# Where layer 0's bias is added and the gate weights are prepared, and where the combines stand

**Profiler page.** One profiled execution on the slowest core, in us unless ns is written; L12 is line 12 of the kernel. 1 busy time (PEld: TensorE's weight loads), 2 busy tenths in 40 slices (PEclk: granted clock), 3 DMA queues, 4 the chain that ended last, 5 costly groups with the idle time before them and its releaser, 6 DMA issues.

```text
span 450.6 us, 6372 instructions
## 1 busy us (share of the span) xinstructions
PE 422.6 (94%) x2294; PEld 203.0 (45%) x2294; DVE 303.2 (67%) x808; ACT 207.1 (46%) x349; POOL 119.4 (27%) x155
## 2 busy tenths in 40 slices
PE   5299799999999999999999999999999999999991
PEld 1034234443444434455555455555444444445471
DVE  3575959775867596556746537768758666567873
ACT  2277567767776687617544434344312212021200
POOL 8112613211510020014211212343333343401111
PEclk9779999999999999999999999999999999999997
DMA  8999999999999992001100110000000010100000
GB/s 115 152 168 108 107 107 108 107 113 111 107 109 112 110 108 37 0 1 23 25 12 13 23 25 1 2 0 1 1 1 12 13 23 14 29 20 25 12 25 23
DMA packets 24894, 23.70 MB, mean 53 GB/s; under 512 B 14368, under 2 KB 16288, under 8 KB 24864
## 3 DMA queue, kind: packets, MB, share of 16 engines
q0 software_dynamic: 9360, 16.78, 37.2%
q1 hardware_dynamic: 15216, 6.33, 5.8%
q10 hardware_dynamic: 288, 0.20, 0.2%
HBM read 69.44 MB, written 1.05 MB: 156 GB/s over the span
## 4 chain that ended last, share of the span: by engine, by line
PE 80%; DVE 9%; DMA 3%; issue 2%; POOL 2%; ACT 2%; POOLq 0%; DVEq 0%
PE Y L924 42%; PE both L837 17%; PE Y L816 8%; PE Y L828 3%; PE both L795 2%; PE both L798 2%; DMA xrow<-in_xrow 2%; PE both L790 2%; PE both L844 2%; DVE work L559 2%; DMA adjT<-in_adjT 1%; POOL rstd L242 1%; PE both L802 1%; ACT wgt L358 1%; DVE work L491 1%
## 5 line engine op out<-in xcount | busy, mean ns | idle before, releaser
L924 PE MATMUL Y<-adjT,S 128*128 128x512 fp8e4 (+1 forms) x1056 | 232.9, 373 | 0.5 <-POOL S L257 0.5
L924 PEld LDWEIGHTS Y<-adjT,S 128*128 128x128 f16 x1056 | 101.6, 98 | 109.8 <-POOL S L257 1.5
L358 ACT ACTIVATE wgt<-both 128x512 int16<-128x512 f32 x192 | 114.0, 597 | 45.5 <-PE both L837 38.1
L242 POOL TENSOR_TENSOR rstd<-stat,mhalf 128x4 f32<-128x4 f32 (+2 forms) x29 | 37.6, 1295 | 175.8 <-DVE stat L464 175.8
L837 PE MATMUL both<-adjT,fix 128*128 128x512 fp8e4 x192 | 74.1, 386 | 1.5 <-DMA adjT<-in_adjT 0.7
L837 PE MATMUL both<-adjT,tri 128*128 128x512 fp8e4 x192 | 74.8, 389 | 0.0
L816 PE MATMUL Y<-wgt,S 128*128 128x512 bf16 x192 | 74.1, 386 | 0.0
L485 DVE SCALAR_TENSOR_TENSOR work<-Y,yT 64x512 f32<-64x512 f32 x30 | 20.8, 694 | 57.2 <-ACT yT L320 56.8
L320 ACT ACTIVATE yT<-Y 64x512 f32<-64x512 f32 x30 | 17.6, 587 | 86.8 <-PE Y L924 59.6
L270 POOL DMA_DIRECT2D adjT<-in_adjT x63 | 33.8, 551 | 66.7 <-DMA adjT<-in_adjT 66.7
L559 DVE SCALAR_TENSOR_TENSOR work<-work,adjT 128x1024 int16<-128x1024 int16 x32 | 42.9, 1361 | 0.0
(11 more groups left out here) (115 smaller groups left out, 385.3 us busy)
## 6 DMA issues: line engine op xcount, KB each, us to landing
adjT<-in_adjT POOLq DMA_DIRECT2D x63, 256.0 KB, 39.7
out_rows<-xrow SPq DMA_DIRECT2D x7, 128.0 KB, 1.9
xrow<-in_xrow SPq DMA_DIRECT2D x1, 640.0 KB, 8.3
hrow<-in_w_gates SPq DMA_DIRECT2D x1, 512.0 KB, 13.4
biases<-in_biases SPq DMA_DIRECT2D x1, 416.0 KB, 7.6
x<-S SPq DMA_TRANSPOSE x24, 2.4
xrow<-in_xrow SPq DMA_DIRECT2D x1, 256.0 KB, 4.6
adjT<-in_adjT POOLq DMA_DIRECT2D x2, 128.0 KB, 6.4
```

The source lines that it names most:

```text
L242: nc.gpsimd.tensor_tensor(rstd[:, 0:blocks], stat[:, 2, 0:blocks], mhalf[:, 0:blocks], ALU.pow)\
L358: nc.scalar.activation(wgt[:, c, tiles % 2, :], V[c][:, :], ACT.Relu).then_inc(w_ready[c], 1)
L924: mm = nc.tensor.matmul(bank(layer, g)[:, 0:nb * P], S[layer % 2][:, jb, :], cols[:, jb, :], start=(jb == 0), stop=(jb == JB - 1), skip_gr ...
```

**Old kernel.**

- time, median of 3 runs: 452.27 us (451.43 to 452.58)
- profiled execution: 452.59 us, its span 450.6 us
- mean granted clock of TensorE: 0.977
- TensorE busy: 422.6 us (94%)
- VectorE busy: 303.2 us (67%)
- ScalarE busy: 207.1 us (46%)
- GpSimd busy: 119.4 us (27%)
- load of all gate weights, issue to landing: 512 KB, 13.4 us
- load of the biases, issue to landing: 416 KB, 7.6 us

**Reference program.**

```python
mask = (adj != 0).astype(support.dtype)           # layer 0
rank = jnp.cumsum(mask, axis=1)
deg = rank[:, -1:]
k = jnp.minimum(deg, float(MAX_NEIGH))
pos = rank - (deg - k)
w = mask * jnp.where(pos > 0, DECAY ** (k - pos), 0.0)
out = w @ support + bias                          # support = x @ weight
...
def _ggc(x, adj, W, wih, whh, bih, bhh):          # twice, with relu behind each
    m = adj @ (x @ W)
    gi = m @ wih.T + bih
    gh = x @ whh.T + bhh
    ...
...
out = a_norm @ g_data @ W                         # a_norm: adj + eye, scaled by degree
...
neigh = jnp.matmul(adj, features) / deg
data = jnp.concatenate([features, neigh], axis=-1)
return jnp.matmul(data, W.T)
...
x = _layernorm(x + _L0_gnn_ref(x, adj, L0_gnn_weight, L0_gnn_bias), axis=-1)
```

**Modification.**

- SyncE loads layer 0's bias by itself behind the first part of the rows; the other biases and the gate weights are loaded once the last load of the first quarter has landed, the gate weights into the second half of `x16` instead of `hrow`.
- The add of layer 0's bias to all rows moves from GpSimd (between its load issues) to VectorE, ahead of the first masked sum.
- The gate weights, their product on TensorE and the scaling of the gate biases move from the first quarter to the second (`gate_weights`, and slot 20 of quarter 1 on TensorE).
- In layers 1 to 4 most combines stand one to four products later than they did.

```diff
@@ -107,7 +107,7 @@
         eye8 = sb("eye8", [P, P], FP8)
         w_y = sb("w_y", [P, 4 * D])
 
-        gate_pack = hrow[:, 0:JB // 2, :].rearrange("p b d -> p (b d)")
+        gate_pack = x16[:, N // 2:N].bitcast(F32)
         w_h, w_i = [gate_pack[:, 6 * D * i:6 * D * (i + 1)].rearrange("p (l c) -> p l c", l=2) for i in range(2)]
         w_m = gate_pack[:, 12 * D:16 * D].rearrange("p (l c) -> p l c", l=2)
 
@@ -140,6 +140,7 @@
         load = [sem(f"load{i}") for i in range(NLOAD)]
         first_tile = sem("first_tile")
         w_y_in = sem("w_y_in")
+        bias0_in = sem("bias0_in")
         biases_in = sem("biases_in")
         gate_in = sem("gate_in")
         gate_prod = sem("gate_prod")
@@ -216,9 +217,12 @@
                 if i == 2:
                     sp.wait_ge(first_tile, 16)
                 sp.dma_start(xrow[:, lo * B:hi * B, :], a["xrow"][:, lo * B:hi * B, :]).then_inc(x_in[i], 16)
+                if i == 0:
+                    sp.dma_start(bias0, a["biases"][:, 0:D].to_broadcast([P, D])).then_inc(bias0_in, 16)
             sp.wait_ge(load[3], 16)
-            sp.dma_start(biases[:, :], a["biases"].to_broadcast([P, 13 * D])).then_inc(biases_in, 16)
             sp.dma_start(w_y[:, :], a["w_y"]).then_inc(w_y_in, 16)
+            sp.wait_ge(load[NLOAD - 1], 16)
+            sp.dma_start(biases[:, D:13 * D], a["biases"][:, D:13 * D].to_broadcast([P, 12 * D])).then_inc(biases_in, 16)
             sp.dma_start(gate_pack, a["w_gates"]).then_inc(gate_in, 16)
             for layer in TURNS:
                 for g in range(G):
@@ -268,12 +272,6 @@
                                 .then_inc(landed, 16)
                     else:
                         pool.dma_start(adjT[:, q, 2 * jp:2 * jp + 2, :], a["adjT"][q, jp]).then_inc(load[i % NLOAD], 16)
-                    if i == 2 * NLOAD - 2:
-                        pool.wait_ge(const_ready, CONSTS)
-                        pool.wait_ge(biases_in, 16)
-                        pool.wait_ge(s_ready, G)
-                        nc.gpsimd.tensor_tensor(xrow[:, :, :], xrow[:, :, :],
-                                                bias0[:, None, :].to_broadcast([P, JB, D]), ALU.add).then_inc(bias_added, 1)
                     if q >= 2 and n == 5:
                         root(q - 2, 2 * B)
             root(Q - 2, 2 * B)
@@ -500,8 +498,6 @@
             def rows0(q, out=True):
 
                 pair = xrow[:, 2 * q * B:(2 * q + 2) * B, :]
-                if q == 0:
-                    dve.wait_ge(bias_added, 1)
                 dve.wait_ge(combined, 2 * q + 2)
                 both_halves(lambda h: nc.vector.tensor_tensor(wide[0][:, h * B:(h + 1) * B, :], rowsum(0, h),
                                                               pair[:, h * B:(h + 1) * B, :], ALU.add))
@@ -604,8 +600,13 @@
                                                    op0=ALU.mult, op1=ALU.add).then_inc(const_ready, 1)
                     nc.vector.scalar_tensor_tensor(out=fix_sum[:, :], in0=identity, scalar=float(KEEP), in1=consts[:, P:2 * P],
                                                    op0=ALU.mult, op1=ALU.add).then_inc(const_ready, 1)
+            dve.wait_ge(bias0_in, 16)
+            dve.wait_ge(s_ready, G)
+            nc.vector.tensor_tensor(xrow[:, :, :], xrow[:, :, :], bias0[:, None, :].to_broadcast([P, JB, D]), ALU.add)\
+                .then_inc(bias_added, 1)
             sum_quad(0, MASKED[0])
             mask_quad(0, MASKED[0])
+            dve.wait_ge(bias_added, 1)
             dve.wait_ge(w_y_in, 16)
             w_o = w_y[:, 0:2 * D].rearrange("p (l c) -> p l c", l=2)
             did(nc.vector.tensor_scalar(w_o16[:, :, 0, :], w_o, SCALE, None, ALU.mult))
@@ -618,16 +619,26 @@
                                            op0=ALU.mult, op1=ALU.subtract).then_inc(const_ready, 1)
             nc.vector.tensor_scalar(w_y[:, 3 * D:4 * D], w_y[:, 3 * D:4 * D], 2.0 ** (127 - MAX_NEIGH) / SCALE, None,
                                     ALU.mult).then_inc(const_ready, 1)
-            dve.wait_ge(gate_in, 16)
-            did(nc.vector.tensor_scalar(wx16[:, :, 0, :], w_h, GATE / SCALE, None, ALU.mult))
-            after()
-            nc.vector.scalar_tensor_tensor(out=wx16[:, :, 1, :], in0=w_h, scalar=GATE / SCALE, in1=wx16[:, :, 0, :],
-                                           op0=ALU.mult, op1=ALU.subtract).then_inc(gate_const, 1)
-            dve.wait_ge(biases_in, 16)
-            nc.vector.tensor_tensor(gbias[:, :, D:3 * D], gbias[:, :, D:3 * D], brz, ALU.add).then_inc(gate_const, 1)
-            dve.wait_ge(gate_const, 2)
-            nc.vector.tensor_scalar(gbias[:, :, :], gbias[:, :, :], GATE, None, ALU.mult).then_inc(gate_const, 1)
-            dve.wait_ge(gate_const, 3)
+
+            def gate_weights():
+
+                dve.wait_ge(gate_in, 16)
+                did(nc.vector.tensor_scalar(wx16[:, :, 0, :], w_h, GATE / SCALE, None, ALU.mult))
+                after()
+                nc.vector.scalar_tensor_tensor(out=wx16[:, :, 1, :], in0=w_h, scalar=GATE / SCALE, in1=wx16[:, :, 0, :],
+                                               op0=ALU.mult, op1=ALU.subtract).then_inc(gate_const, 1)
+                dve.wait_ge(biases_in, 16)
+                nc.vector.tensor_tensor(gbias[:, :, D:3 * D], gbias[:, :, D:3 * D], brz, ALU.add).then_inc(gate_const, 1)
+                dve.wait_ge(gate_const, 2)
+                nc.vector.tensor_scalar(gbias[:, :, :], gbias[:, :, :], GATE, None, ALU.mult).then_inc(gate_const, 1)
+                dve.wait_ge(gate_prod, 2)
+                prod = gates[0][:, 0:4:2, 0:3 * D]
+                did(nc.vector.tensor_scalar(wm16[:, :, 0, :], prod, GATE, None, ALU.mult))
+                after()
+                nc.vector.scalar_tensor_tensor(out=wm16[:, :, 1, :], in0=prod, scalar=GATE, in1=wm16[:, :, 0, :],
+                                               op0=ALU.mult, op1=ALU.subtract).then_inc(gate_const, 1)
+                dve.wait_ge(gate_const, 4)
+
             for q in range(Q):
                 if q >= 1:
                     sum_quad(q, MASKED[0])
@@ -638,16 +649,11 @@
                 for quad in MASKED[1:]:
                     sum_quad(q, quad)
                     mask_quad(q, quad)
+                if q == 1:
+                    gate_weights()
                 pick_degree(q, 0)
                 pick_degree(q, 1)
                 take_y(0, 2 * q + 1)
-                if q == 0:
-                    dve.wait_ge(gate_prod, 2)
-                    prod = gates[0][:, 0:4:2, 0:3 * D]
-                    did(nc.vector.tensor_scalar(wm16[:, :, 0, :], prod, GATE, None, ALU.mult))
-                    after()
-                    nc.vector.scalar_tensor_tensor(out=wm16[:, :, 1, :], in0=prod, scalar=GATE, in1=wm16[:, :, 0, :],
-                                                   op0=ALU.mult, op1=ALU.subtract).then_inc(gate_const, 1)
                 if q < Q - 1:
                     sum_degree(q)
             rows0(Q - 1)
@@ -860,9 +866,16 @@
                 if q >= 1 and s == 3:
                     if q == 1:
                         pe.wait_ge(const_ready, CONSTS)
+                    if q == 2:
                         pe.wait_ge(gate_const, 4)
                     combine(0, 2 * q - 2)
                     combine(0, 2 * q - 1)
+                if q == 1 and s == 20:
+                    pe.wait_ge(rows0_ready, 1)
+                    pe.wait_ge(gate_in, 16)
+                    for l in range(2):
+                        mm = nc.tensor.matmul(gates[0][:, 2 * l, 0:3 * D], w_m[0:D, l, :], w_i[0:D, l, :], start=True, stop=True)
+                        mm.then_inc(gate_prod, 1)
                 for quad, k, c in MASKED_AT.get(s, ()):
                     weigh_masked(q, quad, k, c)
                 for u in FILL.get(s, ()) if q >= 1 else ():
@@ -895,12 +908,7 @@
                             if s >= 1 and STEPS[s - 1][0] == "tile":
                                 weigh(q, STEPS[s - 1][1], c)
                         slot(q, s)
-                    if q == 0:
-                        pe.wait_ge(gate_in, 16)
                     for c in range(2):
-                        if q == 0:
-                            mm = nc.tensor.matmul(gates[0][:, 2 * c, 0:3 * D], w_m[0:D, c, :], w_i[0:D, c, :], start=True, stop=True)
-                            mm.then_inc(gate_prod, 1)
                         pe.wait_ge(w_ready[c], (q + 1) * NS)
                         count(q, c, NS - 1, 1, stop=True).then_inc(v_total[c], 1)
                         weigh(q, 0, c)
@@ -946,126 +954,126 @@
 
             def layer1():
 
+                product(1, 2, 0, 2)
                 combine(0, 6)
-                product(1, 2, 0, 1)
+                product(1, 2, 2, 3)
                 combine(0, 7)
-                product(1, 2, 1, 24)
-                product(1, 3, 0, 7)
+                product(1, 2, 3, 24)
+                product(1, 3, 0, 11)
                 open_gates()
-                product(1, 3, 7, 9)
```

(144 more changed lines are left out.)

**Effect.** New time over old: 0.992, so faster.

The changed kernel takes 448.31 us (448.19 to 448.42) where the kernel before takes 452.38 us in the same comparison: 4.1 us less, a ratio of 0.992 with a 95% interval of 0.9902 to 0.9938. In the experiments further down one execution of the kernel before took 2498 us; as a slow run it is left out of every ratio.

What follows compares the result with a forecast made beforehand. TensorE was taken as the bound while layer 0 runs, hardly waiting outside that stage. The terms -2.9 - 1.7 + 2.3 - 0.3 gave -2.6 us, from 452.3 to 449.7 us, 8 times in 10 between 447.8 and 451.6.

Steps and rivals of the forecast that it cites:

- the sum's four terms: Whole kernel: stall wait -2.9 us, half clock behind it -1.7, add on VectorE +2.3, later combines -0.3; together -2.6 us.
- the combines' term: Layers 1 to 4: later combines win a few tenths at most, as TensorE's waits on them are small; counted 0.3 us.
- The stall of the second masked group: First quarter, layer 0: without GpSimd's add, TensorE's 2.9 us wait goes, and 1.7 us of half clock with it.
- The add ahead of the first masked sum: First quarter: bias add on VectorE takes 2.3 us, none hidden; TensorE's wait grows from 7.8 to 10.1 us.
- the same stretch: Behind TensorE's first wait: the clock, already at half there, was expected to stay so equally long.
- The gate parameters: Gate weights, about 3 us of VectorE, move into the second quarter's idle time; the moved loads take nothing from a wait.
- The rival: Adjacency loads eat the stall's gain, add costs 2.3 us, layer boundaries 1 us: near 454 us; slower by over 0.3%: 0.06.

**Why the prediction came out inside its range, and which steps failed.**

4.1 us were won where 2.6 us were forecast. The direction was right, and the measured 448.3 us lies in the range of 447.8 to 451.6 us. But two of the sum's four terms were mis-sized: the combines brought 2.8 us more than was counted, and the add cost 1.1 us more. That the time fell inside the range is in part luck, as the two errors have opposite signs: with the combines' term alone put right the sum would have been 446.9 us, below the range.

**The main cause of the measured gain is the later place of the combines, which was given 0.3 us and brought 3.1 us.** A combine is a group of small matmuls with a layer's weights, set among the matmuls of the next product. With their places alone changed the kernel took 449.33 us against 452.46 us. The failed step is the sentence that the later combines can win a few tenths at most because TensorE's waits on them are that small. They only looked small. A combine waits for messages that VectorE finishes, and before the change it came up too close to their end: TensorE began five combines of the gated steps 0.27 to 0.31 us late, eight more 0.04 to 0.06 us, and six of layer 3 0.14 to 0.17 us, 2.7 us over all, each of them 0.15 us behind the end of VectorE's instruction. The profile draws each 512-column matmul 0.38 us long although one starts every 0.216 us, and a delay within that overlap shows neither as a wait nor as idle time. The Trainium skill, page "Perfetto Trace Analysis", section "Identifying the Most-Contended Engine", says that matmul busy time is not a good measure of how close TensorE is to its roofline, and section "Tensor Engine Instruction (MATMUL, LD_WEIGHTS)" that a matmul's end is estimated; the trace agrees, as the engine was 94% busy in both kernels while the part behind layer 0 got 3.0 us shorter. The delay did show in the weight loads: 22 idle times of the combines' loads, with nothing shown that ended them, 9.2 us together, before the change and none after it. That is more than was lost, as a combine's first load can run ahead of its matmul (by 0.22 us where nothing was late).

**The stall of the second masked group: the step held.** The forecast was that without GpSimd's add of the bias TensorE's second wait and the half clock behind it would go, 4.6 us. GpSimd's add held a product of VectorE for 4.5 us (5.77 us instead of 1.22 us, which it takes with the add left out), TensorE waited 2.9 us for it and ran 3.7 us at half clock behind it. With the add left out altogether the kernel took 447.33 us, 5.1 us less than before. In its profiled execution the clock also came back 2.8 us behind the end of the first wait instead of 4.8 us, which may be the rest; that was not tested by itself.

**The add ahead of the first masked sum was mis-sized: 2.3 us were counted, 3.4 us it cost.** The add itself is 2.29 us. (The two lengths it was worked out from give 1.02 ns for each further element and not 1.05, so 2.2 us, a difference without weight.) But the bias now has a load of its own, queued behind the first part of the rows, and with it the first adjacency tile landed 1.3 us later and the last rows 1.0 us later; the forecast had no term for that load. TensorE's first masked sum began at 26.06 us instead of 22.63 us. The wait ahead of it was forecast at 10.1 us and is 10.0 us, but that agreement hides the rest: TensorE came to it 1.2 us later than before, as it had waited 4.2 instead of 3.0 us for the first adjacency tile. With that load set behind all the rows the changed kernel took 447.35 us instead of 448.31 us. With the bias's part of the change alone the kernel took 451.45 us, 1.0 us less than before.

**The clock behind the first wait: "the same stretch" was about right.** From the end of the wait TensorE ran at half clock (0.50, the lower level of 1.2 GHz) for 4.8 us before and 4.2 us after; that is 0.3 us in the change's favour. Layer 0 then adds up: 2.9 us of wait, 1.8 us of half clock and these 0.3 us, less 3.4 us, are 1.6 us, and the trace shows 1.5 us.

**The gate parameters: the step held.** They fit into idle time of the second quarter: VectorE's six instructions there end at 100.1 us, and it is idle for 4.6 us behind them. The kernel with the bias's part alone and the whole change open their third quarter's combine 0.1 us apart.

**The rival**, adjacency loads that take over where the stall was and rows that come late at the layer boundaries, did not occur: no wait of TensorE for a load but the first is left, and the wait for layer 3's last rows got shorter by 0.4 us.

**What to carry to other kernels.**

Where matmuls are drawn longer than the distance of their starts, ask for the starts, not for the waits: last start plus the beat against the next start, and the idle time of the weight loads. A small job set among a stream of matmuls should stand a little behind the time at which its operands are ready. Here combines that came due up to 0.16 us ahead of the end of their operand, or less than 0.15 us behind it, cost 2.7 us in all; set one to nine matmuls later they cost nothing. Before an elementwise job moves from GpSimd to VectorE, price what it blocks where it is, and what the loads that it now needs early push back.

**What the runs showed of the hardware that was not expected.**

- One broadcast load of 256 bytes to each of 128 partitions, queued as the second of SyncE's loads, moved the landing of the first adjacency tile from 5.6 to 5.9 us after its issue to 7.21 us, in both kernels that had it. In the windows from 2 to 4 us the DMA moved 127 GB/s with it in the changed kernel and 211 GB/s in the kernel before.
- TensorE began each of the 19 late combines 145 to 147 ns behind the end of the VectorE instruction that it waited for, whether that made it 0.04 or 0.31 us late. Even operands that were ready 0.09 us ahead of the due time cost 0.06 us.
- Behind a wait of nearly the same length (10.0 us) TensorE stayed at half clock for 4.2 us in one kernel and 6.0 us in another; a start that is 1.4 us earlier can lose part of itself that way.
